# Two homes for the lent rows, 18 lent columns instead of 16 in a wide pass, and host-packed weight pieces, in a recommendation kernel

## The chip, the cores and the metric

The kernel runs on one core of a Trainium2 chip. The metric is the device time of one execution in microseconds (us), the median of the runs. The profile is that of one execution.

## What is computed

For each of 2048 samples, 26 fields of 8 table rows each are gathered and summed (an embedding bag). The 26 sums of 64 numbers are the 1664 features of the sample. Three residual blocks and a head follow, all in float32.

```python
pooled = emb_table[x].sum(axis=2)               # x: (2048, 26, 8), table: (125000, 64)
feat = pooled.reshape(x.shape[0], -1)           # (2048, 1664)
for w1, b1, w2, b2 in three_blocks:             # hidden sizes 1024, 1024, 512
    h = jax.nn.relu(feat @ w1 + b1)
    feat = jax.nn.relu(h @ w2 + b2 + feat)
return jax.nn.sigmoid(feat @ lin_w + lin_b)
```

## The kernel before

**Passes.** The 2048 samples are 16 units of 128. Seven wide passes take two units each, and two narrow passes at the end take one each. The features are on the partitions, in 13 chunks of 128 (two fields a chunk). A wide pass has 52 fields in the order chunk, unit, field of the chunk; a narrow one has 26.

**Gathering.** A column is one row of the table for each of 128 samples, so a field has 8 columns. GpSimd (POOL) gathers a column with one indirect DMA at L233, into `rows`, which has 12 slots of one field. POOL may run so far ahead of the adding. The last chunk (12) is different: its fields go to `shared`, and only 4 of the 8 columns of each are POOL's. The other 4 columns are lent: SyncE (SP) fetches those of field 0 (L567) and ScalarE's queue (ACT) those of field 1 (L482). They fetch row by row, one DMA of 256 bytes for each sample: 128 DMAs a column. The byte address of each row is first read from the tile `lent_at` into a register by one load of 16 values (`rows_at`, L193). In a wide pass POOL thus issues 48 x 8 + 4 x 4 = 400 indirect DMAs, in a narrow one 200; SP and ACT issue 1024 row DMAs each in a wide pass and 512 each in a narrow one. `shared` has one place for each field of chunk 12, so SP and ACT begin the rows of a pass when the pass before has been pooled whole (`stage` at L573, `fetch` at L477).

**Adding.** VectorE (DVE) sums the 8 columns of a field in one reduction at L293 and counts it in `fields_pooled`. It does so in two places: while a pass runs its later matrices, DVE pools the first fields of the next pass between its other work, 19 of 52 (or 19 of 26 for the first narrow pass, 9 for the last), spread evenly over the matrix blocks by `fields_due`. The rest it pools while the first matrix of that pass runs.

**Matrices.** TensorE (PE) turns each pooled chunk (L385), DVE copies it to `feat` (L307), and PE multiplies it by the 8 blocks of the first matrix (L402) as it comes. The five later matrices (L432) have 416 blocks of 128x128, and each block is two instructions in the trace. DVE adds biases and residuals. In the last pass ACT takes over the copies and activations (`help_last`).

**Weights.** The six matrices are cut into 12 pieces that go round a ring of 4 slots. Each piece comes in 4 DMAs (`load_part`, L545) that SP issues between its row DMAs. The DMAs of piece j + 4 wait until PE has used piece j (`piece_used`), and `over` = 0.75 spreads all 48 of a pass over the first three quarters of the rows. SP also loads the indices of the next pass (`load_idx`, L537).

**Order on a queue.** Each engine runs its own instructions in order: on SP and ACT a wait holds back every row DMA behind it.

Of the kernel before, what the change touches and what calls it, by code (L numbers as in the profile page):

```python
# [6 lines left out]
def build_rec(nc, r_x, table, w1s, b1s, w2s, b2s, lin_w, lin_b, out):  # L7
# [14 lines left out]
    BLOCKS = len(w1s)  # L22
    HC = [w.shape[1] // P for w in w1s]
# [13 lines left out]
    LENT = {2: ((4, 4), (4, 4)), 1: ((4, 4),)}  # L37
    LAST = CHUNKS - 1
    OWN = FIELDS - FPC
# [4 lines left out]
    QUARTERS = 4  # L44
    BANDS = P // QUARTERS
    ROW_BYTES = DIM * 4
    ROW_SHIFT = ROW_BYTES.bit_length() - 1
    assert OWN % SLOTS == 0 and ROW_BYTES == 1 << ROW_SHIFT

    def lent(p_units, u, f):  # L50
        return LENT[p_units][u][f]

    ALL_PASSES = [(p * WIDE, WIDE) for p in range(WIDE_PASSES)] + [
        (WIDE_PASSES * WIDE + p, 1) for p in range(NARROW_PASSES)]
    BAND_OF_PASS = {(units, f): QUARTERS * sum(lent(units, u, f) for u in range(units))
                    for units in (WIDE, 1) for f in range(FPC)}

    def band_start(p, units, f):  # L60

        wide, narrow = BAND_OF_PASS[WIDE, f], BAND_OF_PASS[1, f]
        return p * wide if units == WIDE else p * narrow + WIDE_PASSES * (wide - narrow)

    BAND_ALL = [band_start(PASSES, 1, f) for f in range(FPC)]


    matrices = [w for pair in zip(w1s, w2s) for w in pair]
    ROWS = [w.shape[0] // P for w in matrices]
    COLS = [w.shape[1] // P for w in matrices]  # L70
    PIECES = []
    for i, (rs, cs) in enumerate(zip(ROWS, COLS)):
        r_cut, c_cut = (rs + 1) // 2, (cs + 1) // 2
        PIECES += ([(i, 0, r_cut, 0, cs), (i, r_cut, rs, 0, cs)] if i == 0 else
                   [(i, 0, rs, 0, c_cut), (i, 0, rs, c_cut, cs)])
    PIECE_COUNT = len(PIECES)

    PARTS = 4
# [24 lines left out]
    def rows_before(p, units):  # L103
        return units_before(p, units) * (OWN // SLOTS * BAG * 16)
# [5 lines left out]
    BASE = SLOTS + WIDE * FPC  # L110
# [3 lines left out]
    def fields_due(blocks, units):  # L114
        return blocks * 19 * units // (WIDE * LATER)

    ctx = ExitStack()
    with ctx:
# [12 lines left out]
        lent_idx = [sb(f"lent_idx_{f}", [BANDS, BAND_ALL[f]], r_x.dtype) for f in range(FPC)]  # L131
        lent_at = [sb(f"lent_at_{f}", [BANDS, BAND_ALL[f]], r_x.dtype) for f in range(FPC)]
# [26 lines left out]
        other_lent_loaded = sem("other_lent_loaded")  # L159
        lent_at_ready = sem("lent_at_ready")  # L160
# [29 lines left out]
        def rows_at(engine, f, p, units, u, q):  # L190

            start = band_start(p, units, f) + QUARTERS * sum(lent(units, v, f) for v in range(u))
# [6 lines left out]
        def lent_home(u, f, j, q, b):  # L199
            s = j * BANDS + q  # L200
            return shared[s:s + 1, u, f, b * DIM:(b + 1) * DIM].bitcast(U8)
# [4 lines left out]
        def lent_source(p, u, f):  # L206

            first, units = ALL_PASSES[p]
            n = first + u
            return r_x[n * P:(n + 1) * P, FIELDS - FPC + f, 0:lent(units, u, f)].rearrange(  # L210
                "(j q) b -> q j b", q=BANDS)

        def lent_place(p, u, f):
            _, units = ALL_PASSES[p]
            each = lent(units, u, f)
            start = band_start(p, units, f) + QUARTERS * sum(lent(units, v, f) for v in range(u))
            return lent_idx[f][:, start:start + QUARTERS * each].rearrange("q (j b) -> q j b", b=each)


        LENT_LOADS = [sum(units * FPC for _, units in some) for some in (ALL_PASSES[:1], ALL_PASSES[1:])]  # L220
# [4 lines left out]
        def _(pool):  # L225
# [11 lines left out]
            def gather(p, units):  # L237
                for n, (g, u, f) in enumerate(field_order(units)):
# [6 lines left out]
                    if g == LAST:  # L245

                        pool.wait_ge(fields_pooled, BASE + fields_before(p, units))
                        pool.sem_inc(fields_begun, 1)
                        for b in range(lent(units, u, f), BAG):
                            column(shared[:, u, f, :], b, idx, u, col + b).then_inc(pool_landed[u][f], 16)  # L250
                    else:

                        freed = n - SLOTS + 1 if n >= SLOTS else n - SLOTS + 1 - FPC
                        if n < SLOTS and units == WIDE:
                            freed = n - SLOTS + 1 - WIDE * FPC
                        pool.wait_ge(fields_pooled, fields_before(p, units) + (BASE + freed))  # L256
                        pool.sem_inc(fields_begun, 1)  # L257
                        for b in range(BAG):
                            column(rows[:, n % SLOTS, :], b, idx, u, col + b).then_inc(rows_landed[n % SLOTS], 16)

            with pool.Fori(0, WIDE_PASSES) as p:
                gather(p, WIDE)
# [4 lines left out]
        def _(dve):  # L267
            dve.sem_inc(fields_pooled, BASE)

            def landed_by(p, units, of, u, f):  # L270

                wide, narrow = of(lent(WIDE, u, f)), of(lent(1, 0, f))
                if units == WIDE:
                    return (p + 1) * wide
# [358 lines left out]
```

## Time and profile before

| | us |
|---|---|
| median of 3 runs (lowest, highest) | 4126.12 (4124.73, 4128.4) |
| the profiled execution's own time | 4124.86 |
| its span, first to last instruction | 4123.0 |
| POOL busy in the span | 3020.0 (73%), 3206 instructions |
| PE busy | 2119.0 (51%) |
| DVE busy | 806.8 (20%) |
| mean granted clock of PE | 0.779 of full speed |

The span is 1.86 us shorter than the execution's own time. An engine's busy time counts its instructions but not the time between them in which it fetches and issues the next one. Issuing DMAs, loading registers and waiting are not counted as busy either, so SP, whose whole work is that, has no busy time in the profile; its work is seen in its queue's rows (SPq, and ACTq for ScalarE).

### The profile page before, as it was taken

How to read it: one execution, taken by the hardware profiler on the slowest of the kernel's cores; microseconds unless marked ns; L12 is line 12 of the kernel's file. 1: busy time of each engine (PE TensorE's matmuls, PEld its weight loads, DVE VectorE, ACT ScalarE, POOL GpSimd, SP SyncE). 2: the span in 40 equal slices, each digit the busy share in tenths (PEclk: the TensorE clock that was granted, in tenths of full speed). 3: DMA queues.
4: the chain of work that ended last, by engine and by line, in shares of the span. 5: the costliest groups of instructions: out<-in, count | busy, mean ns of one | idle time of the engine just before them, and what ended most of it. 6: DMA issues, size and time to landing. Idle time of an engine off the chain costs nothing.

```text
span 4123.0 us, 61874 instructions
## 1 busy us (share of the span) xinstructions
PE 2119.0 (51%) x9803; PEld 1776.0 (43%) x9803; DVE 806.8 (20%) x1356; ACT 33.4 (1%) x89; POOL 3020.0 (73%) x3206
## 2 busy tenths in 40 slices
PE   0021296513964159541686317843187611996629
PEld 0020285412853048431574216732176411876529
DVE  0111121211212122121221112211122211232211
ACT  0000000000000000000000000000000000000001
POOL 7777777777777777777777777777777777777760
PEclk9965698756987579775897658976598755998769
DMA  3332254532545225452344524444244442556545
GB/s 65 68 70 45 29 153 91 133 69 44 149 87 142 53 65 136 88 148 38 85 126 99 137 29 103 114 111 118 28 126 105 119 96 28 172 145 201 176 124 182
DMA packets 272628, 422.18 MB, mean 102 GB/s; under 512 B 99955, under 2 KB 129988, under 8 KB 272196
## 3 DMA queue, kind: packets, MB, share of 16 engines
q1 hardware_dynamic: 148640, 310.57, 25.5%
q0 software_dynamic: 102400, 105.06, 14.1%
q10 hardware_dynamic: 21156, 2.24, 1.9%
q14 instruction: 339, 2.78, 0.2%
q8 instruction: 93, 1.52, 0.1%
HBM read 417.57 MB, written 0.01 MB: 101 GB/s over the span
## 4 chain that ended last, share of the span: by engine, by line
POOL 40%; SPq 30%; issue 20%; PE 5%; DMA 4%; DVE 1%; POOLq 0%; ACT 0%; DVEq 0%
POOL rows L233 38%; SPq L567 22%; SPq L193 6%; PE sums L432 4%; POOL shared L233 2%; SPq L545 2%; DMA weights<-in_w 2%; PE first_sum L402 1%; DMA rows<-in_emb_table,idx_a 1%; DVE pooled L293 1%; DMA shared<-in_emb_table,idx_b 1%; DMA rows<-in_emb_table,idx_b 0%; PE first_sum L445 0%; POOLq L256 0%; POOLq L257 0%
## 5 line engine op out<-in xcount | busy, mean ns | idle before, releaser
L233 POOL DMA_INDIRECT rows<-in_emb_table,idx_a x1792 | 1690.8, 944 | 549.6 <-issue 545.6
L233 POOL DMA_INDIRECT rows<-in_emb_table,idx_b x1280 | 1207.7, 944 | 390.7 <-issue 388.8
L432 PE MATMUL sums<-hidden,weights 128*128 128x256 f32 (+1 forms) x4680 | 975.8, 369 | 194.4 <-DMA weights<-in_w 194.0
L432 PEld LDWEIGHTS sums<-hidden,weights 128*128 128x128 f32 x4680 | 834.5, 198 | 336.8 <-issue 235.1
L385 PE MATMUL turned<-ident,pooled 128*128 128x128 f32 x208 | 56.8, 363 | 1266.7 <-DVE pooled L293 1216.9
L402 PE MATMUL first_sum<-feat,weights 128*128 128x256 f32 (+1 forms) x1872 | 487.7, 426 | 374.5 <-DVE feat L307 226.6
L293 DVE TENSOR_REDUCE pooled<-rows 128x64 f32<-128x512 f32 x384 | 387.0, 1016 | 1492.5 <-DMA rows<-in_emb_table,idx_b 1241.9
L432 PE MATMUL sums<-feat,weights 128*128 128x256 f32 (+1 forms) x2808 | 576.9, 369 | 144.0 <-DMA weights<-in_w 144.0
L432 PEld LDWEIGHTS sums<-feat,weights 128*128 128x128 f32 x2808 | 506.3, 199 | 213.0 <-issue 149.1
L402 PEld LDWEIGHTS first_sum<-feat,weights 128*128 128x128 f32 x1872 | 397.3, 236 | 445.8 <-issue 195.1
L385 PEld LDWEIGHTS turned<-ident,pooled 128*128 128x128 f32 x208 | 30.8, 175 | 1290.7 <-DVE pooled L293 1233.2
L318 DVE SCALAR_TENSOR_TENSOR sums<-sums,vecs,feat 128x256 f32<-128x256 f32 (+1 forms) x351 | 162.4, 463 | 861.9 <-PE sums L432 859.3
L328 DVE TENSOR_SCALAR hidden<-sums,vecs 128x256 f32<-128x256 f32 (+1 forms) x96 | 44.8, 467 | 576.1 <-PE sums L432 576.1
L233 POOL DMA_INDIRECT shared<-in_emb_table,idx_b x128 | 120.8, 943 | 39.0 <-issue 39.0
L323 DVE TENSOR_SCALAR feat<-sums 128x256 f32<-128x256 f32 (+1 forms) x312 | 127.2, 408 | 10.7
L307 DVE COPY feat<-turned 128x256 f32<-128x256 f32 (+1 forms) x104 | 41.5, 400 | 204.9 <-PE turned L385 204.9
L445 PE MATMUL first_sum<-feat,vecs 128*1 128x256 f32 (+1 forms) x234 | 63.5, 359 | 1.1 <-DVE feat L323 0.2
L293 DVE TENSOR_REDUCE pooled<-shared 128x64 f32<-128x512 f32 x32 | 32.4, 1015 | 136.2 <-DMA shared<-in_emb_table,idx_b 106.3
L487 ACT ACT_TABLE_LOAD x6 | 7.7, 1283 | 3439.1 <-issue 3439.1
L328 DVE TENSOR_SCALAR hidden<-first_sum,vecs 128x256 f32<-128x256 f32 (+1 forms) x64 | 26.4, 462 | 9.8 <-PE first_sum L402 9.8
L445 PEld LDWEIGHTS first_sum<-feat,vecs 128*1 128x1 f32 x234 | 10.7, 81 | 37.2 <-issue 27.6
L505 ACT ACTIVATE feat<-sums 128x128 f32<-128x128 f32 x39 | 10.8, 277 | 53.8 <-DVE sums L318 53.8
(17 smaller groups left out, 20.4 us busy)
## 6 DMA issues: line engine op xcount, KB each, us to landing
shared<-in_emb_table SPq DMA_DIRECT2D x8192, 0.2 KB
shared<-in_emb_table ACTq DMA_DIRECT2D x8192, 0.2 KB
weights<-in_w SPq DMA_DIRECT2D x126, 768.0 KB
weights<-in_w SPq DMA_DIRECT2D x63, 1024.0 KB
weights<-in_w SPq DMA_DIRECT2D x72, 896.0 KB
weights<-in_w SPq DMA_DIRECT2D x90, 384.0 KB
rows<-in_emb_table,idx_a POOLq DMA_INDIRECT x1792
weights<-in_w SPq DMA_DIRECT2D x45, 512.0 KB
```

What stands on the lines that cost most here:

```text
L193: _, vals = nc.values_load_multi_w_load_instructions(lent_at[f][q:q + 1, bass.ds(start, QUARTERS * lent(units, u, f))], engines=[engine], ...
L233: return pool.indirect_dma_start(out=to[:, at * DIM:(at + 1) * DIM], out_offset=None, in_=table, in_offset=bass.IndirectOffsetOnAxis(ap=id ...
L293: nc.vector.tensor_reduce(out=pooled[:, g, u, f * DIM:(f + 1) * DIM], in_=source.rearrange("p (b d) -> p d b", b=BAG), axis=AX_X, op=ALU.a ...
L318: nc.vector.scalar_tensor_tensor(out=total, in0=total, scalar=vecs[:, col:col + 1], in1=feat[:, m, 0:N], op0=ALU.add, op1=ALU.add).then_in ...
L323: nc.vector.tensor_scalar_max(feat[:, m, 0:N], total, 0.0).then_inc(feat_ready, 1)
L328: nc.vector.tensor_scalar(out=hidden[:, m, 0:N], in0=total, scalar1=vecs[:, col:col + 1], scalar2=0.0, op0=ALU.add, op1=ALU.max).then_inc( ...
L385: last = nc.tensor.transpose(turned[:, k % 2, u * P:(u + 1) * P], pooled[:, k, u, :], ident[:, :])
L402: last = nc.tensor.matmul(first_sum[:, m, 0:N], block_of(j, k, m), feat[:, k, 0:N], start=(k == 0 and m % PER_BANK == 0), stop=(k == CHUNK ...
L432: last = nc.tensor.matmul(sums[:, bank, 0:N], block_of(j, k, m), inputs[:, k, 0:N], start=(k == 0), stop=(k == ROWS[i] - 1))
L445: last = nc.tensor.matmul(first_sum[0:1, 0, 0:N], vecs[:, col:col + 1], feat[:, k, 0:N], start=(k == 0), stop=(k == CHUNKS - 1))
L545: sp.dma_start(to.rearrange("p (k c) -> p k c", k=z - a), matrices[i].rearrange("(k p) c -> p k c", p=P)[:, a:z, c0 * P:c1 * P]).then_inc( ...
L567: sp.dma_start(lent_home(u, 0, j, q, b), row_of(at[n])).then_inc(sp_landed[u][j], 16)
```

## The change

Three things change, with some that go with them. In the diff the parts follow each other: constants, address loads, DVE at the start, ScalarE's order, SyncE.

1. **Two homes.** In a wide pass the lent fields are no longer the four of chunk 12. Unit 0 lends its two fields of chunk 7, unit 1 its two fields of chunk 12. `shared` keeps its size; its two halves are now two homes that come free at different times, home 0 when chunk 7 of unit 0 of the pass before is pooled, home 1 when that pass is pooled whole. A narrow pass lends chunk 12 as before; the first uses home 0, the second home 1.
2. **Five columns lent in unit 1.** SP and ACT fetch 4 columns of each field of unit 0 and 5 of each of unit 1. Since only one unit of a chunk is lent now, a wide pass has two lent fields for each of them and POOL issues 48 x 8 + 2 x 4 + 2 x 3 = 398 indirect DMAs. SP and ACT issue 9 columns each, 1152 row DMAs. A narrow pass stays at 200 and 512.
3. **Weight pieces laid out by the host.** Each piece is a tensor of its own in memory, one contiguous run for each partition, and it comes in two DMAs instead of four: 24 a pass.

Also: one register load brings 32 row addresses instead of 16; the addresses are laid out for it by turning them on PE at the start; DVE pools 27 fields of the next wide pass (was 19) during the later matrices, still 19 for the first narrow pass, and 10 (was 9) for the last; the two narrow passes of POOL are written out instead of looped; SP's weight DMAs are spread between the fractions `first` and `last` of its rows.

```diff
-    LENT = {2: ((4, 4), (4, 4)), 1: ((4, 4),)}
-    LAST = CHUNKS - 1
+    LENT = {2: ((4, 4), (5, 5)), 1: ((4, 4),)}
+    LENT_CHUNK = {WIDE: (7, CHUNKS - 1), 1: (CHUNKS - 1,)}
+    LOADED = 32
-    PARTS = 4
+    PARTS = 2
+    SHARED_END = [LENT_CHUNK[WIDE][u] * WIDE * FPC + (u + 1) * FPC for u in range(WIDE)]
+    BASE = WIDE * FIELDS
+    def homes_freed(p, units, u):
+        if units == WIDE:
+            return fields_before(p, WIDE) + (BASE - WIDE * FIELDS + SHARED_END[u])
+        return BASE + (WIDE_PASSES - 1) * WIDE * FIELDS + SHARED_END[home_of(p, 1, u)]
-    def fields_due(blocks, units):
-        return blocks * 19 * units // (WIDE * LATER)
+    DUE = {(WIDE, WIDE): 27, (WIDE, 1): 19, (1, 1): 10}
...
+        def rows_at(engine, f, unit, b, j):
+            q = f * BAG + b
             _, vals = nc.values_load_multi_w_load_instructions(
-                lent_at[f][q:q + 1, bass.ds(start, QUARTERS * lent(units, u, f))], engines=[engine],
+                lent_at[q:q + 1, bass.ds(unit * P + j * LOADED, LOADED)], engines=[engine],
...
+            for n, (u0, u1, loads) in enumerate(((0, WIDE, WIDE), (WIDE, UNITS, WIDE + 1))):
+                dve.wait_ge((first_lent_loaded, other_lent_loaded)[n], loads * 16)
+                nc.vector.tensor_copy(lent_num[:, u0:u1, :], lent_idx[:, u0:u1, :]).then_inc(lent_num_ready, 1)
+                dve.wait_ge(lent_turned, n + 1)
+                nc.vector.tensor_scalar_mul(
+                    lent_at[:, u0 * P:u1 * P],
+                    first_sum.rearrange("p m n -> p (m n)")[0:FPC * BAG, u0 * P:u1 * P],
+                    float(ROW_BYTES)).then_inc(lent_at_ready, 1)
...
-            with act.Fori(1, WIDE_PASSES) as p:
-                fetch(p, WIDE)
-                finish(p - 1, WIDE)
-            fetch(WIDE_PASSES, 1)
-            finish(WIDE_PASSES - 1, WIDE)
+            fetch(1, WIDE, 0)
+            fetch(1, WIDE, 1)
+            with act.Fori(2, WIDE_PASSES) as p:
+                fetch(p, WIDE, 0)
+                finish(p - 2, WIDE)
+                fetch(p, WIDE, 1)
+            fetch(WIDE_PASSES, 1, 0)
+            finish(WIDE_PASSES - 2, WIDE)
+            fetch(PASSES - 1, 1, 0)
+            finish(WIDE_PASSES - 1, WIDE)
...
             def load_part(j, part):
-                i, r0, r1, c0, c1 = PIECES[j]
-                a, z = (r0 + (r1 - r0) * n // PARTS for n in (part, part + 1))
-                width = (c1 - c0) * P
-                to = weights[:, j % WSLOTS, (a - r0) * width:(z - r0) * width]
-                sp.dma_start(to.rearrange("p (k c) -> p k c", k=z - a),
-                             matrices[i].rearrange("(k p) c -> p k c", p=P)[:, a:z, c0 * P:c1 * P]
+                _, r0, r1, c0, c1 = PIECES[j]
+                a, z = ((r1 - r0) * n // PARTS * (c1 - c0) * P for n in (part, part + 1))
+                sp.dma_start(weights[:, j % WSLOTS, a:z], piece_data[j][:, a:z]
                              ).then_inc(weight_landed[j % WSLOTS], 16)
+            def stage(p, units, before, first, last):
+                halves = sum(LENT[units][u][0] for u in range(units)) * QUARTERS * 2
+                parts = (WSLOTS if before is None else PIECE_COUNT) * PARTS
+                half = loaded = 0
+                for u in range(units):
+                    home = home_of(p, units, u)
+                    sp.wait_ge(fields_pooled, homes_freed(p, units, u))
+                    sp.sem_inc(sp_fetch_begun, 1)
+                    for b, j in product(range(LENT[units][u][0]), range(QUARTERS)):
+                        at = rows_at(SP_ENGINE, 0, units_before(p, units) + u, b, j)
+                        for n in range(LOADED):
+                            sp.dma_start(lent_home(home, 0, j * LOADED + n, b), row_of(at[n])
+                                         ).then_inc(sp_landed[home][j], 16)
+                            if n % (LOADED // 2) < LOADED // 2 - 1:
+                                continue
+                            half += 1
+                            due = int((half / halves - first) / (last - first) * parts + 1e-6)
+                            while loaded < min(parts, due):
+                                if before is None:
+                                    load_part(loaded // PARTS, loaded % PARTS)
+                                else:
+                                    next_part(before, loaded // PARTS, loaded % PARTS)
+                                loaded += 1
+                            if before is not None and half == halves // 4:
+                                sp.wait_ge(fields_pooled, fields_before(p, units) + BASE)
+                                load_idx(p, units, 1)
+                            if half == halves * 3 // 4 and not is_last(p):
+                                sp.wait_ge(fields_pooled, fields_before(p, units) + (BASE + IDX_HALF * units * FPC))
+                                load_idx(p + 1, 1 if into_narrow(p) else WIDE, 0)
-            stage(0, WIDE, 1, WIDE, None, 0.75)
+            stage(0, WIDE, None, 0, 0.7)
             with sp.Fori(1, WIDE_PASSES - 1) as p:
-                stage(p, WIDE, p + 1, WIDE, p - 1, 0.75)
-            stage(WIDE_PASSES - 1, WIDE, WIDE_PASSES, 1, WIDE_PASSES - 2, 0.75)
-            stage(WIDE_PASSES, 1, WIDE_PASSES + 1, 1, WIDE_PASSES - 1, 1)
-            stage(WIDE_PASSES + 1, 1, None, None, WIDE_PASSES, 0.75)
+                stage(p, WIDE, p - 1, 0.04, 0.64)
+            stage(WIDE_PASSES - 1, WIDE, WIDE_PASSES - 2, 0.04, 0.64)
+            stage(PASSES - 2, 1, WIDE_PASSES - 1, 0, 1)
+            stage(PASSES - 1, 1, PASSES - 2, 0.1, 0.65)
```

## Rows read from the trace of the kernel before

**Rows 1.** The page: busy time of the engines, and the chain that ended last.

```profile
PE 2119.0 (51%) x9803; PEld 1776.0 (43%) x9803; DVE 806.8 (20%) x1356; ACT 33.4 (1%) x89; POOL 3020.0 (73%) x3206
...
POOL 40%; SPq 30%; issue 20%; PE 5%; DMA 4%; DVE 1%; POOLq 0%; ACT 0%; DVEq 0%
```

**Rows 2.** The groups of POOL's indirect DMAs: busy us, mean ns, idle before, releasers.

```profile
L233 POOL DMA_INDIRECT rows<-in_emb_table,idx_a x1792 | 1690.8, 944 | 549.6 <-issue 545.6 <-DVE pooled L293 4.0
L233 POOL DMA_INDIRECT rows<-in_emb_table,idx_b x1280 | 1207.7, 944 | 390.7 <-issue 388.8 <-DVE pooled L293 1.8
L233 POOL DMA_INDIRECT shared<-in_emb_table,idx_b x128 | 120.8, 943 | 39.0 <-issue 39.0
```

**Rows 3.** The timeline at the start and over the end: start us, us, what.

```profile
4.19 1.10 POOL L233 DMA_INDIRECT rows<-in_emb_table,idx_a  x1 [2.73 <-issue]
...
3960.20 53.02 SPq L567 DMA_DIRECT2D shared<-in_emb_table  x128
...
3999.05 0.95 POOL L233 DMA_INDIRECT shared<-in_emb_table,idx_b  x1 [0.30 <-issue]
...
4014.28 1.93 DVE L293 TENSOR_REDUCE pooled<-shared 128x64 f32<-128x512 f32 x2 [18.53 <-DMA shared<-in_emb_table]
4016.27 0.47 PE L385 MATMUL turned<-ident,pooled 128*128 128x128 f32 x1 [4.53 <-DVE pooled L293]
...
4017.10 3.79 PE L402 MATMUL first_sum<-feat,weights 128*128 128x128 f32 x16 [0.36 <-ACT feat L498]
```

**Rows 4.** The source view of L233 for POOL's very last gather.

```profile
DMA to landing us min/median/max: 2.4/2.4/2.4
```

**Rows 5.** SP's queue in the timeline, one wide pass (the pattern repeats 48 times).

```profile
1505.20 0.40 SPq L537 DMA_DIRECT2D idx_b<-in_r_x  x1
1509.87 5.17 SPq L567 DMA_DIRECT2D shared<-in_emb_table  x16
1515.09 0.41 SPq L545 DMA_DIRECT2D weights<-in_w  x1
1516.89 5.11 SPq L567 DMA_DIRECT2D shared<-in_emb_table  x16
...
1848.81 0.41 SPq L545 DMA_DIRECT2D weights<-in_w  x1
1850.63 5.32 SPq L567 DMA_DIRECT2D shared<-in_emb_table  x16
...
1865.17 97.60 SPq L567 DMA_DIRECT2D shared<-in_emb_table  x240
2004.77 0.40 SPq L537 DMA_DIRECT2D idx_b<-in_r_x  x1
```

**Rows 6.** The source view of L193, register loads of 16 values: duration ns min/median/max.

```profile
L193 SPq TENSOR_LOAD <-lent_at x512: 1131/1177/1512, 4.7 to 4006.8; - x171
L193 ACTq TENSOR_LOAD <-lent_at x512: 1196/1262/1533, 19.7 to 3969.2; - x171
```

**Rows 7.** SP's and the engines' waits: total us, times, longest.

```profile
SPq L537 <- DVE pooled L293: 327.3, 8, 65.0
...
DVE pooled L293 <- DMA rows<-in_emb_table,idx_b: 1241.9, 151, 15.5
...
PE sums L432 <- DMA weights<-in_w: 338.0, 41, 16.7
```

**Rows 8.** Windows: us, busy (count) of PE, PEld, DVE, ACT, POOL; clock, DMA share, GB/s.

```profile
1515.00:1540.00 25.00, 25.00 (x118) 22.00 (x117) 9.09 (x19) 0.00 (x0) 18.89 (x21) 1.00 0.51 146
...
1715.00:1740.00 25.00, 17.63 (x66) 12.00 (x66) 7.36 (x15) 0.00 (x0) 18.87 (x20) 0.80 0.42 89
...
3765.00:3790.00 25.00, 25.00 (x226) 25.00 (x226) 10.43 (x29) 0.00 (x0) 18.89 (x21) 1.00 0.77 240
...
4015.00:4040.00 25.00, 23.38 (x185) 23.08 (x186) 4.80 (x12) 5.46 (x19) 0.00 (x0) 0.86 0.93 341
```

**Rows 9.** PE's first matrix after an idle stretch at a wide pass's end.

```profile
1505.42 5.88 PE L402 MATMUL first_sum<-feat,weights 128*128 128x256 f32 x16 [14.27 <-DVE feat L307]
...
1512.04 3.72 PE L402 MATMUL first_sum<-feat,weights 128*128 128x256 f32 x16 [0.52 <-DVE feat L307]
```

More of the change, by code:

```diff
@@ L21, in build_rec @@
     FPC = P // DIM
-    BLOCKS = len(w1s)
-    HC = [w.shape[1] // P for w in w1s]
+    BLOCKS = len(b1s)
+    HC = [b.shape[0] // P for b in b1s]
     HMAX = max(HC)
@@ L32, in build_rec @@
     IDX_HALF = 7
-    LENT = {2: ((4, 4), (4, 4)), 1: ((4, 4),)}
-    LAST = CHUNKS - 1
-    OWN = FIELDS - FPC
+    LENT = {2: ((4, 4), (5, 5)), 1: ((4, 4),)}
+    LENT_CHUNK = {WIDE: (7, CHUNKS - 1), 1: (CHUNKS - 1,)}
     SLOTS = 12
     UNITS = BATCH // P
-    QUARTERS = 4
-    BANDS = P // QUARTERS
+    LOADED = 32
+    QUARTERS = P // LOADED
+    MOST = [max(some[f] for of in LENT.values() for some in of) for f in range(FPC)]
     ROW_BYTES = DIM * 4
     ROW_SHIFT = ROW_BYTES.bit_length() - 1
[L48 to L75, printed above, removed]
+    assert ROW_BYTES == 1 << ROW_SHIFT
+    ROWS, COLS = blocks_of(shapes)
+    PIECES = cut_pieces(shapes)
     PIECE_COUNT = len(PIECES)
-    PARTS = 4
+    PARTS = 2
     assert PIECE_COUNT % WSLOTS == 0
@@ L197, in rows_at, with lent_home, load_lent @@
             return vals
-        def lent_home(u, f, j, q, b):
-            s = j * BANDS + q
-            return shared[s:s + 1, u, f, b * DIM:(b + 1) * DIM].bitcast(U8)
+        def lent_home(home, f, s, b):
+            return shared[s:s + 1, home, f, b * DIM:(b + 1) * DIM].bitcast(U8)
         def row_of(at):
             return table_bytes[bass.ds(at, ROW_BYTES)].rearrange("(a c) -> a c", a=1)
[L206 to L220, printed above, removed]
+        def load_lent(engine, u0, u1, step, chunk, done):
+            src = r_x[u0 * P:u1 * P, chunk * FPC:(chunk + 1) * FPC, :].rearrange(
+                "(u s) f b -> s u (f b)", s=P)
+            engine.dma_start(lent_idx[:, u0:u1:step, :], src[:, ::step, :]).then_inc(done, 16)
         block = ctx.enter_context(nc.Block())
@@ L235, in column, with gather @@
                     in_offset=bass.IndirectOffsetOnAxis(ap=idx[:, u, col:col + 1], axis=0))
-            def gather(p, units):
+            def gather(p, units, before):
                 for n, (g, u, f) in enumerate(field_order(units)):
@@ L258, in gather @@
                         for b in range(BAG):
-                            column(rows[:, n % SLOTS, :], b, idx, u, col + b).then_inc(rows_landed[n % SLOTS], 16)
+                            column(rows[:, o % SLOTS, :], b, idx, u, col + b).then_inc(rows_landed[o % SLOTS], 16)
             with pool.Fori(0, WIDE_PASSES) as p:
-                gather(p, WIDE)
-            with pool.Fori(WIDE_PASSES, PASSES) as p:
-                gather(p, 1)
+                gather(p, WIDE, WIDE)
+            for p in range(WIDE_PASSES, PASSES):
+                gather(p, 1, WIDE if p == WIDE_PASSES else 1)
         @block.vector
@@ L589, in stage, with is_last, into_narrow @@
                 assert loaded == parts
-                if after is not None:
-                    sp.wait_ge(fields_pooled, fields_before(p, units) + (BASE + units * FIELDS))
-                    load_idx(after, after_units, 1)
+            def is_last(p):
+                return isinstance(p, int) and p == PASSES - 1
+            def into_narrow(p):
+                return isinstance(p, int) and p >= WIDE_PASSES - 1
             load_idx(0, WIDE, 0)
+            for u in range(WIDE):
+                load_lent(sp, u, u + 1, 1, LENT_CHUNK[WIDE][u], first_lent_loaded)
@@ L621 @@
     for name in _INS:
-        a = np.ascontiguousarray(inputs[name if name == "r_x" else f"L0_rec_{name}"])
-        arrays[f"in_{name}"] = a
+        arrays[f"in_{name}"] = np.ascontiguousarray(inputs[name if name == "r_x" else f"L0_rec_{name}"])
+    matrices = [np.asarray(inputs[f"L0_rec_w{half}_{i}"]) for i in range(3) for half in (1, 2)]
+    shapes = [m.shape for m in matrices]
+    pieces = []
+    for j, (i, r0, r1, c0, c1) in enumerate(cut_pieces(shapes)):
+        blocks = matrices[i].reshape(-1, 128, shapes[i][1])[r0:r1, :, c0 * 128:c1 * 128]
+        pieces.append(f"piece_{j}")
+        arrays[f"in_piece_{j}"] = np.ascontiguousarray(blocks.transpose(1, 0, 2)).reshape(128, -1)
+    for name in _INS + pieces:
+        a = arrays[f"in_{name}"]
         aps[name] = nc.dram_tensor(f"in_{name}", a.shape, mybir.dt.from_np(a.dtype),
```

171 lines of the change are left out of this document (83 added, 88 removed).

## Prediction

> **What bounds the kernel now.** I read the page first for how busy each engine is and which chain ended last. POOL is busy for 73% of the span, PE for 51%, and the chain is mostly POOL and SP's queue [rows 1]. 73% hides that POOL is full: the groups of its gathers show why. 3200 indirect DMAs took 1690.8 + 1207.7 + 120.8 = 3019.3 us, and the 979.3 us idle before them is "issue" but for 5.8 us [rows 2]. So one gather costs 3998.6 / 3200 = 1.2496 us, and POOL never really waits. The timeline agrees: the first starts at 4.19, the last at 3999.05 [rows 3], so (3999.05 - 4.19) / 3199 = 1.2488 us each. I use 1.2488.
>
> Then the end. POOL's last gather lands 2.4 us after its issue [rows 4], at 4001.45, but DVE adds the last two fields only at 4014.28, after 18.53 us of idle time that ended with a landing of SP's rows. SP issues row DMAs from 3960.20 to 4013.22 without a break. From the end of the adding at 4016.21 the last chunk and the later matrices take the rest of the span, 106.8 us [rows 3], with PE close to full: 185 matmuls in 25 us against 226 in a full window of the same shape [rows 8]. So the span is POOL until 4001.45, SP for 13 us more, and a PE tail.
>
> Last, who is near the limit. In a wide pass of 400 x 1.2488 = 499.5 us SP's rows run from 1509.87 to 1962.77 [rows 5]; the rest is a wait for DVE [rows 7]. DVE mostly waits for POOL's rows. PE waits 338 us for weights [rows 7], which costs nothing while POOL never waits.
>
> **POOL's work.** A wide pass has 398 gathers instead of 400, seven times, a narrow one 200 as before: 14 gathers less. 14 x 1.2488 = **17.5 us**, and all of it is on the path. That the price of one gather stays is read from its three groups: 944, 944, 943 ns [rows 2], whatever tile and index. The bound on the other side of this term is nothing gained, if POOL gets to wait.
>
> **SP's work, which pays for it.** Before, 1024 rows, 63 loads and 48 weight DMAs took 452.9 us. From the end of a weight DMA at 1515.50 to the next row at 1516.89 is one load with its surroundings, 1.39 us; a weight DMA costs about 0.46. That leaves 452.9 - 87.6 - 22 = 343 us, 0.335 us a row (the stretch without weights has 0.325, the slowest batch shown 0.333) [rows 5]. Now there are 1152 rows (386 us), 24 weight DMAs (11 us), two index loads (1 us) and 36 loads of 32 values: 398 + 36 l. No row shows a load of 32. If the number of values costs nothing, l is 1.39; if it costs in proportion, one more 1.16 us [rows 6] makes it 2.55. The pass of SP is then 448 to 490 us. I take the middle, 469, as no row leans either way. POOL's new pass is 398 x 1.2488 = 497.0. Both ends fit, the upper with only 7 us to spare. ACT issues the same rows without weights, so it fits too; its loads are 0.09 us longer [rows 6], 3 us in all.
>
> **The new waits on SP.** Fitting in sum isn't enough, as SP is in order. Set 0 at POOL's end of a wide pass p. Home 0 comes free at -207, when 30 fields of p are added (232 columns x 1.2488 = 290 of 497). SP then begins p + 1, loads a piece into slot 0, and at 0.115 of its rows stops for piece 1 (the third of 24 parts is due at 0.04 + 0.6 x 3/24), which is used when the first matrix of p ends, at about +6. Behind that wait stand all its rows. From there 0.885 x 469 = 415 us remain. DVE paces the later matrices to 27 fields = 216 x 1.2488 = 270 us, so piece 11 is used at about 270, where SP stands at 0.04 + 0.6 x 23/24 = 0.615 of its rows; then 0.385 x 469 = 181 us bring it to 451. Home 1 must be full at 497, home 0 (0.444 of the rows, at some 215) at 290. Margins of 46 and 75 us: hidden by POOL. If the cover goes, a late home 1 delays DVE, and POOL only after its 12 slots, 120 us. `load_idx` of half b sits at a quarter of the rows, some 70, and is wanted at 280; half a at three quarters, some 330, wanted at 497.
>
> **PE and DVE.** 832 later matmuls in 270 us are 77 in 25 us; PE did 118 at the full clock and 66 at 0.80 with idle time left [rows 8]. The field adding is unchanged, 1.0 us a field. Were PE at half clock throughout, the phase would take 832 x 25 / 118 x 2 = 353 us, 83 more than the fields, inside the 120 us of slots. So the move from 19 to 27 fields costs nothing. The weights' new layout and their two DMAs remove 24 issues of 0.46 us on SP, counted above; faster transfer is worth nothing, as DVE waits for POOL. If it were slower: the narrowest place is the tail, at 341 GB/s with PE nearly full [rows 8]. The start: the address turning is a few small operations before SP's first row, and SP's first pass, not held by any piece, takes 469 of 497 us; POOL's first gather needs only idx_a, still the first load. Zero, give or take 1 us.
>
> **The end.** In the last wide pass SP is at 451 - 497 = -46 or so, starts the first narrow stage, and is led by the use of pieces to about 195 (19 fields = 190 us). The last stage finds home 1 long free. Its 512 rows cost 171 + 16 x 1.97 + 11 = 214 us, plus a wait of some 20 until the first matrix of pass 7 ends at 253: about 435. The last gather is at 499. Before, home 1 came free with the whole pass, so SP had POOL's own 200 x 1.2488 = 250 us for 171 + 32 x 1.39 + 22 = 238 us of work and its waits, and ended behind POOL; now it should be 60 us ahead. ACT the same. So the end follows POOL: last issue 3999.05 - 17.5 = 3981.6, landing 2.4, one reduction 1.0: 3985.0, against 4016.2 before. That is **13.7 us** beyond the 17.5. After the turned chunk the tail is 106.8 us as now. PE has idled longer before it: its 16 matmuls then ran for 5.88 us where the next 16 took 3.72 [rows 9], 2.2 lost to the lower of its levels (1.2 and 2.4 GHz); in the tail before, 3.79 us for 16 of half the width [rows 3], against 16 x 25 / 226 = 1.8 [rows 8], already lost 2.0. Add 0.5.
>
> **Sum**, against the profiled execution: span 4123.0 - 17.5 - 13.7 + 0.5 = 4092.3; its own time was 1.86 more, 4094.2. The median of the runs was 1.3 above that execution's 4124.86, so **4095.5 us**.
>
> **Rivals.** A: the end stays late. SP's or ACT's rows of the last pass still land after POOL's, because the waits for pieces in the two narrow stages eat the 60 us. Only the 17.5 remain: 4108.6. For it: SP's waits can be long, 65.0 us at the longest before [rows 7]. Against it: a wait for a piece ends with PE, which keeps ahead of POOL's last gather.
>
> B (slower): SP becomes the bound because a load of 32 is dear. Up to l = (497 - 398) / 36 = 2.75 us nothing happens. Beyond it SP's whole row is 8 + 7 x (398 + 36 l) + 2 x (182 + 16 l) = 3158 + 284 l, and it passes the old 4013 at l = 3.0, a load of 2.8 us, 2.4 times that of 16. At three times, l = 3.7, its rows end at 4209 and the kernel takes 4209 + 109 + 3 = 4321. Against it: a fixed part can only make it less than double. The Trainium skill ("Runtime: NRT & Kernel Launch", section "Instruction fetch mechanics") says that bulk register loads cost about 200 ns a register. By that estimate 32 would take 6.4 us and l 6.6, and the kernel would be some 1000 us slower. The trace disagrees: by that rule 16 would take 3.2 us, and they took 1.18 [rows 6].
>
> C: partial. Busier rings make SP's rows or POOL's landings slower, or the later matrices lag and POOL stalls once or twice; 5 to 15 us of the gain go: about 4105. Batches beside weights already vary [rows 5].
>
> D (slower): PE's later phase with DVE's waits inside it overruns the slots: more than 390 us a pass. Each us beyond costs seven; at 400 us, 4166. Against it: PE needs 176 us at full clock.
>
> E: the gathers and their end don't move, 4126: some unseen floor on POOL.
>
> **Chances.** Forecast 0.70, A 0.10, C 0.08, B 0.05, D 0.04, E 0.03. Range 4088 to 4112: the lower end is the forecast with a start and a tail each a little cheaper, the upper takes in A, C and their spread, and B, D and E are left out. Its own range is 4091 to 4100. A difference of 0.2% (8 us) is about what a measurement of this kernel can tell from no change. Faster by more: forecast, A, C, 0.87 in all with some of C lost; within: E and the rest, 0.04; slower: 0.09.
>
> **What would show it.** Right: 3186 gathers, still 1.25 us apart with no release by DVE; the last starts near 3981.6; the last idle stretch of DVE ends with a landing of POOL's gather; SP's rows of a wide pass take 450 to 490 us and its last row is issued near 3920; PE's waits for weights shrink and DVE's waits for rows move into the later matrices. Wrong: gaps of POOL at "DVE pooled"; the last reduction released by SP's or ACT's landing (A); a load on L193's successor above 2.5 us (B); a later phase of over 390 us with POOL released by DVE (D).

## The result: slower by 8.2%, with the sync engine as the new bound

The changed kernel takes **4462.8 us** (median of 4 runs, 4461.6 to 4466.5) beside 4125.6 for the kernel before; the ratio is 1.0818, 95% interval 1.0804 to 1.0831. The forecast was 4095.5, faster. The span of its profiled execution is 4461.7 us.

The page first: busy time, and the chain that ended last.

```profile
PE 2101.7 (47%) x9819; PEld 1764.3 (40%) x9819; DVE 803.3 (18%) x1356; ACT 32.1 (1%) x88; POOL 3008.9 (67%) x3192
...
SPq 75%; issue 15%; PE 6%; DMA 2%; POOL 1%; DVE 0%; ACT 0%; DVEq 0%; POOLq 0%
```

The engines do as much as before, in a longer span. The chain has moved: before, POOL led it with 40% [rows 1], now SP's queue has 75%. The groups of POOL's gathers (busy us, mean ns, idle before, releasers) say what that did to POOL.

```profile
L239 POOL DMA_INDIRECT rows<-in_emb_table,idx_a x1792 | 1692.1, 944 | 816.6 <-issue 539.4 <-DMA idx_a<-in_r_x 153.7 <-DVE pooled L302 123.5
L239 POOL DMA_INDIRECT rows<-in_emb_table,idx_b x1280 | 1208.4, 944 | 450.0 <-issue 385.2 <-DVE pooled L302 50.4 <-DMA idx_b<-in_r_x 14.4
```

A gather costs its 944 ns as in [rows 2], but POOL now stands still 342 us: 174 for a free slot, which DVE gives late, and 168 for indices, which SP loads late. One such place in POOL's timeline, and what DVE waited for in all:

```profile
2598.15 0.94 POOL L239 DMA_INDIRECT shared<-in_emb_table,idx_b  x1 [0.30 <-issue]
2631.15 0.94 POOL L239 DMA_INDIRECT rows<-in_emb_table,idx_a  x1 [32.05 <-DMA idx_a<-in_r_x]
```

```profile
DVE pooled L302 <- DMA shared<-in_emb_table: 854.4, 10, 138.2
```

Ten times, DVE waited for lent rows, 854 us in all; before, the like was 26. They are SP's rows and not ACT's: at the end ACT issues its last row at 4197 us, SP at 4352. SP has next to no idle time: the 327 us in which it waited for DVE before [rows 7] are gone, and what remains are waits for pieces, 73 us in all, none over 12.4 (63 before). Its queue while weights are due (start us, us, what):

```profile
1100.10 16.22 SPq L593 DMA_DIRECT2D shared<-in_emb_table  x32
1116.37 8.32 SPq L562 DMA_DIRECT2D weights<-in_piece  x1
1124.79 14.82 SPq L593 DMA_DIRECT2D shared<-in_emb_table  x32
1139.76 4.61 SPq L562 DMA_DIRECT2D weights<-in_piece  x1
1144.48 13.13 SPq L593 DMA_DIRECT2D shared<-in_emb_table  x32
1157.65 3.12 SPq L562 DMA_DIRECT2D weights<-in_piece  x1
```

A weight DMA takes 0.4 us to issue in [rows 5]; here some take 3 to 8. And 32 rows with one load between them, about 12.5 us if nothing stalls, take up to 19. The register load itself is in the source view of L211 (min/median/max ns):

```profile
L211 SPq TENSOR_LOAD <-lent_at x284: 2024/2041/2210, 5.7 to 4339.4; - x142
```

The end, in the timeline: POOL's last gather, SP's last rows, the last two additions.

```profile
4310.11 0.96 POOL L239 DMA_INDIRECT shared<-in_emb_table,idx_b  x1 [0.30 <-issue]
...
4334.91 16.89 SPq L593 DMA_DIRECT2D shared<-in_emb_table  x46
...
4352.87 1.93 DVE L302 TENSOR_REDUCE pooled<-shared 128x64 f32<-128x512 f32 x2 [42.74 <-DMA shared<-in_emb_table]
```

POOL's last gather came 328 us later than the 3981.6 that I forecast, and the last addition waited 43 us more for SP, against 19 in [rows 3].

**A ledger of SP's queue.** For each kernel I added up the records of SP's queue over one wide pass, from one load of idx_a to the next (the fifth to the sixth of the program). A row's issue takes 0.228 us in the median; what one takes beyond that I call a stall. "Stalls of rows" is the rows' sum less 0.228 for each; "rest" is register moves and the small gaps between instructions. The last two lines are for the whole program, with 0.37 us for a weight DMA that doesn't stall. One pass is a sample: the changed kernel's wide passes took 544 to 569 us, so differences of a few us between two kernels are better read from the last two lines. The labels are those of the experiments below.

| us in one wide pass | before | changed | e1 | e2 | e3 | e15 | e16 | e5 | b2 |
|---|---|---|---|---|---|---|---|---|---|
| row DMAs | 1024 | 1152 | 1152 | 1152 | 1152 | 1152 | 1152 | 1024 | 1152 |
| their issue | 245.3 | 305.1 | 306.7 | 317.6 | 302.8 | 278.9 | 287.7 | 247.6 | 276.4 |
| stalls of rows in it | 11.8 | 42.4 | 44.0 | 54.9 | 40.1 | 16.2 | 25.0 | 14.1 | 13.7 |
| weight DMAs' issue (number) | 19.0 (48) | 44.7 (24) | 18.0 (48) | 10.7 (24) | 19.3 (48) | 19.2 (48) | 16.6 (24) | 20.6 (48) | 19.0 (48) |
| register loads | 74.6 | 73.5 | 73.3 | 73.6 | 73.4 | 82.3 | 73.3 | 65.5 | 82.0 |
| gaps over 1 us (waits) | 44.3 | 2.5 | 2.9 | 2.8 | 2.9 | 2.4 | 2.5 | 52.7 | 13.8 |
| rest | 116.9 | 125.6 | 125.9 | 124.7 | 125.8 | 130.9 | 124.4 | 112.4 | 129.5 |
| the pass | 500.1 | 551.4 | 526.8 | 529.4 | 524.2 | 513.7 | 504.5 | 498.8 | 520.7 |
| stalls of rows, whole program | 120 | 410 | 392 | 428 | 315 | 150 | 214 | 163 | 131 |
| stalls of weight DMAs, whole program | 17 | 220 | 11 | 16 | 27 | 46 | 49 | 30 | 20 |

The changed kernel's pass is 551 us where POOL's gathers need 497. Without its stalls (42.4 of the rows, 44.7 - 24 x 0.37 = 35.8 of the weight DMAs) and its one wait it would be 471, and I had forecast 469. The growth of the stalls is what I left out.

### The profile page after: what moved, and what is told of

It reads as the page before. It is cut to its first block, busy times and chain, and to the rows that moved or that the text cites. A ratio compares the mean times of both kernels' runs of the same rounds, so it can differ in the third digit from the quotient of the medians.

```text
span 4461.7 us, 64414 instructions
## 1 busy us (share of the span) xinstructions
PE 2101.7 (47%) x9819; PEld 1764.3 (40%) x9819; DVE 803.3 (18%) x1356; ACT 32.1 (1%) x88; POOL 3008.9 (67%) x3192
## 4 chain that ended last, share of the span: by engine, by line
SPq 75%; issue 15%; PE 6%; DMA 2%; POOL 1%; DVE 0%; ACT 0%; DVEq 0%; POOLq 0%
SPq L593 56%; SPq L211 12%; SPq L562 6%; PE sums L445 5%; POOL rows L239 1%; DMA weights<-in_piece 1%; PE first_sum L415 1%; DMA shared<-in_emb_table 1%; DMA rows<-in_emb_table,idx_b 0%; SPq L556 0%; DVE pooled L302 0%; PE first_sum L458 0%; DMA lent_idx<-in_r_x 0%; PE turned L398 0%; DVE feat L316 0%
## 5 line engine op out<-in xcount | busy, mean ns | idle before, releaser
L445 PE MATMUL sums<-hidden,weights 128*128 128x256 f32 (+1 forms) x4680 | 986.3, 372 | 209.2 <-DMA weights<-in_piece 196.4
L415 PE MATMUL first_sum<-feat,weights 128*128 128x256 f32 (+1 forms) x1872 | 457.8, 407 | 1236.3 <-DVE feat L316 1144.7
L415 PEld LDWEIGHTS first_sum<-feat,weights 128*128 128x128 f32 x1872 | 375.3, 224 | 1298.6 <-DVE feat L316 954.7
L239 POOL DMA_INDIRECT shared<-in_emb_table,idx_b x114 | 107.7, 944 | 34.8 <-issue 34.8
L332 DVE TENSOR_SCALAR feat<-sums 128x256 f32<-128x256 f32 (+1 forms) x312 | 127.2, 408 | 10.7
L458 PEld LDWEIGHTS first_sum<-feat,vecs 128*1 128x1 f32 x234 | 10.7, 81 | 37.2 <-issue 27.4
```

The source lines that it names most:

```text
L239: return pool.indirect_dma_start(out=to[:, at * DIM:(at + 1) * DIM], out_offset=None, in_=table, in_offset=bass.IndirectOffsetOnAxis(ap=id ...
L332: nc.vector.tensor_scalar_max(feat[:, m, 0:N], total, 0.0).then_inc(feat_ready, 1)
L415: last = nc.tensor.matmul(first_sum[:, m, 0:N], block_of(j, k, m), feat[:, k, 0:N], start=(k == 0 and m % PER_BANK == 0), stop=(k == CHUNK ...
L445: last = nc.tensor.matmul(sums[:, bank, 0:N], block_of(j, k, m), inputs[:, k, 0:N], start=(k == 0), stop=(k == ROWS[i] - 1))
L458: last = nc.tensor.matmul(first_sum[0:1, 0, 0:N], vecs[:, col:col + 1], feat[:, k, 0:N], start=(k == 0), stop=(k == CHUNKS - 1))
```

## Experiments

Each ratio is to runs of the kernel before made beside that experiment; their medians lay between 4123.9 and 4131.4 us, so times of experiments made at different times compare only to some 8 us, and their ratios better.

**e1, the packed pieces in four DMAs.**

```diff
-    PARTS = 2
+    PARTS = 4
```

> The changed kernel with its packed pieces in four DMAs instead of two (48 a wide pass, 0.4 to 0.9 MB each). In the changed kernel SP is the bound: its 9088 row issues took 2482 us in all and its 216 weight issues 300 us, where 0.228 and 0.37 us each would make 2072 and 80; some 600 us are stalls of the queue, some 70 a wide pass. Theory 1, size of one weight DMA: a big one puts so much in front of the rows that the queue fills; with halves of it the stalls fall to those of before (0.46 us a weight DMA, 100 us of stalls in all) and the time to 4096 to 4120. Theory 2, length of the runs: packed runs of 12 to 16 KB hold up the row packets on the DMA engine; runs are now 6 to 8 KB, still over the 2 to 4 KB of before, so about half of the stalls stay: 4200 to 4350. Theory 3, the rows themselves (order, 1152 of them, two homes): nothing changes, 4460.

4317.5 us, ratio to before 1.0469 (1.0452 to 1.0487): 145 less than the changed kernel. The weight DMAs' issue falls from 44.7 to 18.0 us a pass; the rows' stalls stay. In numbers this is theory 2's range, but the ledger shows that what went were the long weight issues: over the program they fell by 129 us and the rows' by 18, together the 145.

**e2, the old layout in two DMAs.**

```diff
-                _, r0, r1, c0, c1 = PIECES[j]
-                a, z = ((r1 - r0) * n // PARTS * (c1 - c0) * P for n in (part, part + 1))
-                sp.dma_start(weights[:, j % WSLOTS, a:z], piece_data[j][:, a:z]
+                i, r0, r1, c0, c1 = PIECES[j]
+                a, z = (r0 + (r1 - r0) * n // PARTS for n in (part, part + 1))
+                width = (c1 - c0) * P
+                to = weights[:, j % WSLOTS, (a - r0) * width:(z - r0) * width]
+                sp.dma_start(to.rearrange("p (k c) -> p k c", k=z - a),
+                             matrices[i].rearrange("(k p) c -> p k c", p=P)[:, a:z, c0 * P:c1 * P]
```

> The changed kernel with the old layout of the weights in memory (runs of 2 to 4 KB a row of the matrix) and two DMAs a piece. Theory 1 (size of one DMA): the stalls stay, 4400 to 4480. Theory 2 (length of the runs): the stalls go, 4096 to 4130. Theory 3 (the rows themselves): 4460.

4299.4 us, ratio 1.0422 (1.0404 to 1.0439). Neither theory's number: the weight issues no longer stall (10.7 us for 24), and the rows stall more, 54.9 in this pass and 428 beside 410 in the program.

**e3, the weights wholly as before:** old layout, four DMAs.

> The changed kernel with the weights wholly as before: old layout, four DMAs a piece. What is left is the two homes, 18 columns, loads of 32 and the new spread. Theories 1 and 2: 4096 to 4120, the time that was forecast, a little more for 24 further issues a pass. Theory 3 (the rows themselves stall): above 4300.

4251.4 us, ratio 1.0308 (1.0291 to 1.0325). So the packed layout in two DMAs costs 4463 - 4251 = some 211 us, and neither half of it alone: with packed pieces four DMAs save 145, with strided ones 48; at two DMAs the strided layout saves 163, at four 66. Each alone leaves something. SP's queue accounts for the 211 us: between the two kernels its weight DMAs' issues differ by 113 us (300 and 187 in the program) and its rows' by 95. Even without both the kernel is 3% slower than before, between the ranges of the theories: part of theory 3 holds.

**b1, the kernel before with only the weights changed.** The diff is the reverse of e2's, with `PARTS = 2` and the pieces packed by the host.

> The kernel before with only the weights changed: packed pieces in two DMAs, spread over the rows as they were there. SP had 47 us to spare in a wide pass of 499.5. If the weights alone bring 60 to 70 us of stalls a wide pass (theories 1 and 2), SP goes over by some 15 to 25 us a pass and the time rises to 4230 to 4330. If the stalls need the new order of the rows (theory 3), 4126.

4162.6 us, ratio 1.0095 (1.0078 to 1.0111). The weights' part is harmful by itself, but less than I expected, between my two numbers. In the pass of the ledger its 24 weight DMAs took 41.5 us to issue, nearly as in the changed kernel, though here the rows come 16 at a time; the rows stalled 24.9 us, and SP's waits shrank from 44.3 to 10.5 us and covered both. POOL's last gather began at 3999.25, as before, so all of the 39 us (beside 4123.9 for the kernel before run with it) were lost behind it, in the last narrow pass, where SP has no such cover:

```profile
4050.90 2.00 DVE L308 TENSOR_REDUCE pooled<-shared 128x64 f32<-128x512 f32 x2 [52.58 <-DMA shared<-in_emb_table]
```

**e4, rows four partitions apart, by a strided load.** On top of e3:

```diff
-                lent_at[q:q + 1, bass.ds(unit * P + j * LOADED, LOADED)], engines=[engine],
+                lent_at[q:q + 1, bass.ds(unit * P + j, LOADED, QUARTERS)], engines=[engine],
...
-    lent_home(home, 0, j * LOADED + n, b)
+    lent_home(home, 0, j + QUARTERS * n, b)
```

> The run with the weights wholly as before (e3, 4251 us), but each load of 32 takes the samples j, j + 4, j + 8, ... so that rows in a row on the queue go 4 partitions apart. In e3 SP's row issues were 277 us over their 0.23 us each, 83 in the kernel before. Theory 4, the order of the rows: neighbouring partitions one after another bring these stalls, and spread ones don't; some 20 us a pass go, 4110 to 4180. Theory 5, SP's plain sum: 1152 rows x 0.33 + 36 loads x 2.3 + 48 weight DMAs and their waits is over POOL's 497 us whatever the order: within 10 us of 4251.

5280.4 us, ratio 1.2810: outside both. The source view of the load (min/median/max ns) shows what I had changed besides the order:

```profile
L211 SPq TENSOR_LOAD <-lent_at x284: 6630/6652/6835, 5.8 to 5143.9; - x142
```

6.65 us instead of 2.04. With so much rest between the rows, SP's row DMAs stalled for 14 us over the whole program, counting those over 0.3 us, against 277 in e3. The run told nothing about the order, but this is the first sign that rest matters.

**e8, the same order with contiguous loads,** laid out by DVE once at the start, and **e12**, the same on the changed kernel.

```diff
-                    lent_at[:, u0 * P:u1 * P],
-                    first_sum.rearrange("p m n -> p (m n)")[0:FPC * BAG, u0 * P:u1 * P],
+                    lent_at[:, u0 * P:u1 * P].rearrange("q (u j n) -> q u j n", j=QUARTERS, n=LOADED),
+                    first_sum.rearrange("p m n -> p (m n)")[0:FPC * BAG, u0 * P:u1 * P].rearrange(
+                        "q (u n j) -> q u j n", j=QUARTERS, n=LOADED),
...
-                            sp.dma_start(lent_home(home, 0, j * LOADED + n, b), row_of(at[n])
+                            sp.dma_start(lent_home(home, 0, j + QUARTERS * n, b), row_of(at[n])
```

> e4 took 5280 us since each load with a stride took 6.65 us instead of 2.04; its rows hardly stalled, but then the queue had 4.6 us more rest after every 32 rows. Here DVE lays the addresses out in the order of the samples j, j + 4, ... once at the start, so that the rows go 4 partitions apart and each load is contiguous again. 18 columns, weights as before. Theory 4 (neighbouring partitions bring the stalls): the 277 us of stalls in SP's row issues fall to about 100, some 20 us a pass: 4110 to 4160. If the stalls come of rows without rest beside the weights, whatever the order: 4240 to 4260.

> The changed kernel itself (packed pieces, two DMAs each, 18 columns) with only the order of the rows spread by 4 partitions. Theory 4: the part of its stalls that e3 shows without packed pieces goes, 20 us a pass, and the packed ones stay: 4300 to 4340. If the order does nothing: 4450 to 4470.

4255.7 us (ratio 1.0299, 1.0282 to 1.0316) and 4463.4 (1.0803, 1.0785 to 1.0821): nothing, and SP's row stalls are those of e3 and of the changed kernel (315 and 414 us in the program). The order of the rows is out; theory 4 falls.

**e15, two loads of 16 instead of one of 32,** on top of e3. ACT's loads are split in the same way; that part isn't shown.

```diff
-                        at = rows_at(SP_ENGINE, 0, units_before(p, units) + u, b, j)
                         for n in range(LOADED):
-                            sp.dma_start(lent_home(home, 0, j * LOADED + n, b), row_of(at[n])
+                            if n % (LOADED // 2) == 0:
+                                at = rows_at(SP_ENGINE, 0, units_before(p, units) + u, b, j, n)
+                            sp.dma_start(lent_home(home, 0, j * LOADED + n, b), row_of(at[n % (LOADED // 2)])
```

> e3 (18 columns, weights as before, 4251 us) with two loads of 16 between the rows instead of one of 32, so that the queue rests 1.4 us after 16 rows instead of 2.3 after 32. SP's plain work goes up by 36 x (2 x 1.4 - 2.3) = 18 us a wide pass. Theory 6, the bursts of 32 bring the stalls: 277 us of them fall towards the 90 that the kernel before showed with 18 columns, 20 us a pass, and the two cancel: 4240 to 4265. Theory 7, the stalls depend on how long the weights are in flight beside the rows, not on the bursts: 18 us a pass are added, 4330 to 4380.

4241.9 us, ratio 1.0269 (1.0253 to 1.0284). In the ledger SP's loads and the rest grow by 14.0 us, the rows' stalls fall by 23.9, and the pass is 10.5 us shorter with more instructions in it. This is theory 6: with everything else as in e3, bursts of 16 rows stall 150 us in the program and bursts of 32 stall 315. The loads of 32 were meant to spare SP work, and the stalls ate more than that. As b2 below, with bursts of 16 and 20, stalls 131 us, little of the rows' stalls is left to the two homes and the new spread of the weights.

**e16, a quarter of the weights' bytes,** in the changed kernel. It leaves out three quarters of the columns of each weight DMA after the first four pieces, but for piece 5.

```diff
+                z = a + (z - a) // share
...
-                load_part((j + WSLOTS) % PIECE_COUNT, part)
+                load_part((j + WSLOTS) % PIECE_COUNT, part, 1 if j == 1 else 4)
```

> The changed kernel, packed, two DMAs a piece, 18 columns, but from the fifth piece on each weight DMA but those of one piece moves only the first quarter of its columns: what the later matrices multiply is partly an older piece. The number of DMAs, rows, loads and waits stays. If the weights' transfer is what stalls SP's rows: the stalls of 600 us fall under 100, SP's wide pass is 473 to 485 us, under POOL's 497, and the time is the one that was forecast, 4094 to 4102. If anything else in the change holds SP: above 4200.

4142.0 us, ratio 1.0028 (1.0018 to 1.0038). 321 of the 367 us between the forecast and the changed kernel go; number of DMAs, rows and loads are the same. In SP's queue the rows' issues fall by 196 us in the program and the weight DMAs' by 171. The edit makes the contiguous runs shorter as well as the bytes fewer. e2, with the same number of DMAs, short runs and all the bytes, took 4299, so as far as the two compare, some 157 of the 321 us are the bytes alone, and the 163 between the changed kernel and e2 are the layout. And it isn't the forecast: 25 us of row stalls a pass remain, the pass is 504.5, and SP is still over POOL's 497. The weights' transfer is the greater part, and my margin was too thin for the rest.

**e5, 16 columns,** on top of e3: `LENT = {2: ((4, 4), (4, 4)), ...}`.

> e3 with 16 lent columns in a wide pass instead of 18: two homes and loads of 32 stay, POOL is back at 400 gathers. Theory 5: SP's pass of 524 us loses 128 rows x 0.33 and 4 loads x 2.3, 51 us, and is at 473, under POOL's 499.5; POOL bounds again and only the gain at the end is left, 4124 - 13.7 = 4110. Theory 4 with worse stalls than that: 4124 to 4180.

4113.7 us, ratio 0.9968 (0.9956 to 0.9981): 0.3% faster than the kernel before. SP waits 52.7 us in its pass, so POOL bounds again. The end is the one that I had forecast for the changed kernel:

```profile
4002.59 0.94 POOL L239 DMA_INDIRECT shared<-in_emb_table,idx_b  x1 [0.30 <-issue]
4004.99 1.01 DVE L302 TENSOR_REDUCE pooled<-shared 128x64 f32<-128x512 f32 x1 [3.95 <-DMA shared<-in_emb_table,idx_b]
...
4006.78 3.41 PE L415 MATMUL first_sum<-feat,weights 128*128 128x128 f32 x16 [0.35 <-ACT feat L511]
```

The last addition is released by POOL's own gather, 2.4 us after its issue, and 111.7 - 6.0 = 105.7 us of tail follow.

**e7 and e9, 17 columns,** on top of e3: SP keeps 8 and ACT takes 9; e9 with the spread order as well. The diff is against the changed kernel.

```diff
-    LENT = {2: ((4, 4), (5, 5)), 1: ((4, 4),)}
+    LENT = {2: ((4, 4), (4, 5)), 1: ((4, 4),)}
```

> e3 with 17 lent columns: SP keeps 4 columns of each unit and ACT, which has no weights to issue, takes 5 in unit 1. POOL has 399 gathers. Theory 5: SP as in e5, ACT at 1152 x 0.32 + 36 x 2.4 + some 25 of stalls = 480 us, both under 498; 4110 - 7 x 1.25 = 4101. If ACT's rows are as late as SP's: over 4124.

> The same order with 17 columns (SP 8, ACT 9). With 17 columns in neighbouring order POOL's last gather began at 3993.6, but SP's last rows came 20 us late and the gain at the end was lost: 4116 us. Theory 4: SP is in time and the end follows POOL: 4100 to 4106. Otherwise 4116 again.

4116.4 us (0.9975, 0.9965 to 0.9984) and 4121.6 beside a before of 4131.4 (0.9975, 0.9964 to 0.9987). POOL stayed the bound, but the end was lost, as the timeline of e7 shows:

```profile
3993.58 0.94 POOL L239 DMA_INDIRECT shared<-in_emb_table,idx_b  x1 [0.30 <-issue]
4005.97 9.82 SPq L564 DMA_DIRECT2D weights<-in_w  x8
4007.11 1.93 DVE L302 TENSOR_REDUCE pooled<-shared 128x64 f32<-128x512 f32 x2 [19.98 <-DMA shared<-in_emb_table]
```

That is rival A, in another kernel. SP's rows stalled 231 us in this program against 140 in e5 (counting issues over 0.3 us), and 192 in e9, though SP has the same rows: what differs is ACT's extra column, and one gather fewer on POOL in a wide pass. Neither 4101 nor over 4124 came.

**e18, 17 columns and only 3 for SP in a narrow pass:** `1: ((3, 4),)` on top of e7.

> 17 columns in a wide pass (SP 8, ACT 9), weights as before, and SP lends only 3 columns in a narrow pass instead of 4. With 17 columns POOL's last gather began at 3993.6, but SP's last rows landed at 4007, 13 us late. Two more gathers for POOL (2.5 us), 256 rows less for SP in the two narrow passes (85 us and 8 loads). If SP's rows were what kept the end: the end follows POOL, 4116.4 - 4007.1 + 3998.5 = 4108, the fastest so far beside 16 columns at 4114. If not: 4118.

4111.3 us, ratio 0.9954 (0.9940 to 0.9967), the lowest of all; its interval overlaps that of e5. POOL's last gather began at 3999.60 and the last addition at 4002.08, 2.5 us later: the end follows POOL, as expected if SP's rows kept it. The 3 us over the expected 4108 are POOL's: its gathers came 1.2509 us apart where they were 1.2498 in e7.

**b2, the kernel before with 18 columns and nothing else.**

> The kernel before with 18 lent columns and nothing else: one home for each field, loads of 16 and 20 values, four strided DMAs a piece. Theory 5: SP has 1152 x 0.335 + 64 x 1.45 + 24 = 503 us and, as it starts when the pass before is pooled and must end ahead of the pooling of its own, some 8 us around it: 511 us a pass, 7 x 11.5 = 80 us more, 4190 to 4220. If the 18 columns themselves bring further stalls: over 4240.

4266.6 us, ratio 1.0338 (1.0321 to 1.0356), over my range. Its stalls are small (13.7 us), so it isn't the further stalls of my second case; I had put the turn from one pass to the next at 8 us, and SP's gaps there are 13.8, and its work is 507 us where I had added up 503. With the weights as before, 18 columns are too many for SP in either arrangement.

## Why the prediction was wrong

- **What bounds the kernel before:** right. POOL's gathers paced it, and SP ended late.
- **POOL's work:** the price of a gather nearly held, 1.249 to 1.252 us in the sixteen traces where POOL didn't wait; 0.001 us more on 3200 gathers is 3 us. The 17.5 us never came, since POOL got to wait 342 us: the bound on the other side that the prediction names.
- **SP's work: this is the step that failed.** Its plain part came out near, 471 against 469 us a pass, but in part by luck: my 469 held some 14 us of stalls in the price of a row, and the load of 32 with its surroundings took 2.26 us where I had 1.97, inside 1.39 to 2.55, some 10 us a pass more. The terms that were mis-sized are the price of a row and of a weight DMA. I took 0.335 us and 0.46 us from a pass with 16 rows at a time and small weight DMAs [rows 5], and carried them to 32 rows at a time and DMAs of twice the size. Measured, a row had 42.4 / 1152 = 0.037 us of stalls, where 0.012 was in before, and a weight DMA took 1.9 us to issue in place of 0.4. Together that is some 63 of the 82 us by which SP's pass, 551 us, exceeded my 469; it is 54 over POOL's 497. My range for the pass, 448 to 490, held an uncertainty only for the load; the bound from above had 7 us to spare, and the middle 28, where one queue carried both changes.
- **The new waits on SP:** their places were right and they were short (2.5 us in the ledgered pass), because SP was late. Margins of 46 and 75 us for the homes were gone after a pass or two at 54 us over.
- **"Faster transfer is worth nothing":** I asked only whether the new layout could shorten or lengthen the weights' own transfer, and not what it does to the issues on the same queue. Layout and two DMAs together cost 211 of the 367 us (e3), a little more of it in the weight DMAs' own issues than in the rows'.
- **PE and DVE:** that the fields of the later matrices cost nothing is consistent with e5, where POOL never waited beyond the 5.8 us of before. The forecast that PE's waits for weights shrink was wrong in the changed kernel, 366 us against 338 [rows 7], as it ran behind SP.
- **The end:** not seen in the changed kernel, but e5 shows the term. From POOL's last gather to the end of the adding 17.2 us passed before and 3.4 in e5, 13.8 less, where 13.7 was forecast. That the whole kernel gained 13.1 us (4113.7 beside 4126.7), near 13.7 less 0.5, is closer than the parts: by the two traces POOL's last gather came 3.5 us later and the tail was 1.1 us shorter. The 60 us that SP was to be ahead were not there: its last row in e5 was issued at 3982.4, 20 us before POOL's last gather, and one more column on ACT used them up (e7).
- **Rivals:** B named the right engine and the wrong cause; its load would have had to cost 2.8 us and cost 2.04. C named the right cause, and priced it at 5 to 15 us in all, where it was some 78 us a wide pass, against 13 before. Neither saw that stalls can eat a margin of 28 us in 497.

What isn't settled: why a weight DMA's issue itself stalls much only when it is both packed and large (44.7 us a pass, and 41.5 in b1, against 10.7 and 18.0), and how the rows' stalls come of bursts and of bytes together. That the queue fills is my reading of the records; no record here shows its depth.

## What to carry to other kernels

An instruction that issues a DMA has a price that depends on what else is in its queue: when a change makes the neighbours larger or takes rest out from between them, don't carry the price over, and count the stalls against the margin before you give that queue work: here they were 17% of its plain work, and the margin 6%. Take the parts of a change one at a time: the two homes with 16 columns and the old weights (e5) were worth 13 us, and the rest of the change buried them.

## What the runs showed of the hardware

- A register load of 16 neighbouring values takes 1.18 us on SP [rows 6], of 32 neighbours 2.04, so 54 ns for each further one and 64 ns each over all; of 32 values four apart 6.65, 208 ns each over all (e4).
- The prediction set aside what the Trainium skill ("Runtime: NRT & Kernel Launch", section "Instruction fetch mechanics") says, about 200 ns a register for a bulk load. Neighbouring values, 64 to 74 ns each, disagree with it here; the strided load of e4, with its 208 ns, agrees. All of these loads read a tile in on-chip memory.
- Rows of 256 bytes on one queue beside weights stall for 40 us a pass in bursts of 32 and for 16 in bursts of 16 (e3, e15; 315 and 150 us in the program).
- 24 packed DMAs of 0.8 to 2 MB took 44.7 us to issue in a pass, the same bytes in 48 packed ones 18.0, in 24 strided ones 10.7 (changed kernel, e1, e2).
- With one more column a wide pass on ACT's queue, SP's own 8192 rows stalled 91 us more in one kernel and 52 in another (e5 beside e7 and e9): the two queues don't seem independent, though no run varied ACT's rows alone in a kernel whose POOL stayed the same.
